# W2 of seven experts cast to bf16 in DRAM during attention, the work of a unit reordered, and a third Gelu bank, in a transformer layer with a mixture of experts

**Trace summary.** One profiled execution on the slowest core, in us unless ns is written; L12 is line 12 of the kernel. 1 busy time (PEld: TensorE's weight loads), 2 busy tenths in 40 slices (PEclk: granted clock), 3 DMA queues, 4 the chain that ended last, 5 costly groups with the idle time before them and its releaser, 6 DMA issues.

```text
span 1441.7 us, 31433 instructions; the slowest of 8 cores (1408.8 to 1441.7 us)
## 1 busy us (share of the span) xinstructions
PE 1171.6 (81%) x10099; PEld 635.0 (44%) x10099; DVE 739.1 (51%) x1602; ACT 612.0 (42%) x1877; POOL 402.9 (28%) x343
## 2 busy tenths in 40 slices
PE   3799999889999989923887997989978899888910
PEld 1333233322332322313665665656656667566700
DVE  4665866684553745473645544454443444432238
ACT  1345566756678778641222222222222222222327
POOL 2000000100010000123464445645445464543400
PEclk9999999999999999856999999999989999999965
DMA  9903112211061415427987868979688796949267
GB/s 206 165 9 97 65 63 81 80 68 34 35 136 42 111 53 136 102 88 225 298 229 214 257 174 266 277 228 285 191 265 233 229 273 197 306 96 278 35 192 300
DMA packets 76362, 238.64 MB, mean 166 GB/s; under 512 B 29936, under 2 KB 33392, under 8 KB 60656
## 3 DMA queue, kind: packets, MB, share of 16 engines
q1 hardware_dynamic: 36224, 187.70, 39.1%
q0 software_dynamic: 39984, 48.93, 19.0%
HBM read 756.34 MB, written 53.22 MB: 562 GB/s over the span
## 4 chain that ended last, share of the span: by engine, by line
PE 59%; DMA 20%; issue 6%; DVE 6%; DVEq 3%; ACT 3%; POOL 2%; ACTq 0%; POOLq 0%; SPq 0%
PE pb L818 14%; PE pb L830 13%; PE pb L629 8%; PE pb L685 6%; PE pb L712 5%; DMA W2a<-w,idx 5%; DMA W1b<-w,idx 4%; PE pb L638 4%; DMA W2b<-w,idx 3%; PE pb L717 3%; PE pb L648 3%; DMA W1a<-w,idx 3%; DMA WV<-wv 2%; DVEq L986 2%; ACT slab L876 1%
## 5 line engine op out<-in xcount | busy, mean ns | idle before, releaser
L876 ACT ACTIVATE slab<-pb 128x512 bf16<-128x512 f32 (+3 forms) x896 | 316.1, 478 | 187.1 <-PE pb L685 185.4
L967 ACT ACTIVATE hT<-pb,b1p 128x128 bf16<-128x128 f32 x624 | 176.6, 371 | 510.4 <-PE pb L818 508.6
L830 PE MATMUL pb<-W2b,hT 128*128 128x512 bf16 x640 | 148.8, 393 | 18.8 <-DMA W2b<-w,idx 18.8
L520 POOL DMA_INDIRECT tab<-dat,posi x24 | 24.3, 1014 | 488.4 <-DVE posi L1075 485.1
L830 PE MATMUL pb<-W2a,hT 128*128 128x512 bf16 x640 | 145.7, 387 | 15.6 <-DMA W2a<-w,idx 15.6
L712 PE MATMUL pb<-slab,VS 128*64 128x512 bf16 (+3 forms) x640 | 125.8, 380 | 12.5 <-DVE slab L1157 10.6
L717 PE MATMUL pb<-slab,FS 128*64 128x512 bf16 (+3 forms) x640 | 118.6, 359 | 0.0
L818 PE MATMUL pb<-zTa,W1a 128*128 128x128 bf16 x1536 | 97.3, 226 | 21.3 <-DMA W1a<-w,idx 7.1
L830 PEld LDWEIGHTS pb<-W2b,hT 128*128 128x128 bf16 x640 | 63.4, 101 | 95.9 <-issue 29.4
L818 PEld LDWEIGHTS pb<-zTa,W1a 128*128 128x128 bf16 x1536 | 92.7, 102 | 28.4 <-issue 26.9
L830 PEld LDWEIGHTS pb<-W2a,hT 128*128 128x128 bf16 x640 | 62.5, 99 | 90.5 <-issue 22.4
(11 more groups left out here) (276 smaller groups left out, 1759.5 us busy)
## 6 DMA issues: line engine op xcount, KB each, us to landing
wst<-w SPq DMA_DIRECT2D x112, 1024.0 KB
x1f<-x1d SPq DMA_DIRECT2D x4, 2048.0 KB
accf<-accd SPq DMA_DIRECT2D x8, 1024.0 KB, 15.3
y<-accf SPq DMA_DIRECT2D x16, 512.0 KB, 6.5
xt<-x SPq DMA_DIRECT2D x15, 512.0 KB, 4.6
x1d<-xt SPq DMA_DIRECT2D x14, 512.0 KB, 2.8
accd<-at SPq DMA_DIRECT2D x12, 512.0 KB, 3.0
xr<-x SPq DMA_DIRECT2D x10, 512.0 KB, 4.5
```

Source lines behind the costliest of these rows:

```text
L830: r = e.matmul(PB[2 * (u % 2) + hs][:, :], hT[u % 2][:, fc * 128:(fc + 1) * 128], W2s[h][:, fc * 1024 + hs * 512:fc * 1024 + hs * 512 + 51 ...
L876: r = e.activation(slab[it % 4][:, hp * 512 + a0:hp * 512 + a1], PB[2 * (it % 2) + hp][:, a0:a1], AF.Exp, bias=float(bias), scale=0.125)
L967: e.activation(hT[u % 2][:, fc * 128:(fc + 1) * 128], PB[bk][:, c0:c0 + 128], AF.Gelu, bias=b1[:, n:n + 1], scale=1.0).then_inc(s_ge, 1)
```

**Timings so far.**

| what | value |
|---|---|
| median time of 3 runs | 1439.25 us (1439.22 to 1449.96) |
| the profiled execution's own time | 1443.24 us |
| span of the profiled core, the slowest | 1441.7 us |
| spans of the 8 cores | 1408.8 to 1441.7 us |
| PE busy | 1171.6 us (81%) |
| DVE busy | 739.1 us (51%) |
| first expert matmul (L818) starts | 673.34 us |
| last group of expert matmuls (L830) starts, and lasts | 1369.01 us, 7.07 us |
| mean busy share of the DMA engines, 260 to 450 us (attention) | 0.26 |
| the same, 900 to 1060 us (experts) | 0.85 |
| loaded in a run: 16 pieces `wst` | 1024.0 KB each |

**Computes.**

```python
def attn(x):                                  # x: [8, 2048, 1024], one of the 8 per core
    q, k, v = heads(x @ Wq), heads(x @ Wk), heads(x @ Wv)        # 16 heads of 64
    s = q @ k.T / 8 + slope[h] * (key_position - 2047)           # causal mask
    return merge(softmax(s) @ v) @ Wo

def moe(x):                                   # E = 8 experts, top 2 of them for each token
    z = layernorm(x, ln_g, ln_b)
    w = top2_weights(softmax(z @ rW + rb))    # the two weights are normalised to sum 1
    hid = gelu(z @ W1[e] + b1[e])             # W1: [8, 1024, 2048], f32
    outs = hid @ W2[e] + b2[e]                # W2: [8, 2048, 1024], f32
    return x + sum_e(outs * w[e])

x = x + layernorm(attn(layernorm(x)))
x = x + layernorm(moe(x))
```

**Change tried.**

- During attention GpSimd issues 56 DMAs from DRAM to DRAM, one in every fourth step from step 16 on, each of which reads 1 MB of W2 of experts 1 to 7 as f32 and writes it as bf16 (`w2b`). In the experts' part W2 of a run is loaded as bf16 straight into place, in four DMAs of 1 MB; only W1 goes through `wst` and VectorE, in 8 pieces over five units.
- GpSimd's order in a unit: both halves of W2 (once all matmuls of the unit before are done), the list, the adding, b2, the tokens, both halves of W1 for the next unit (once all W1 matmuls of this one are done). Both halves of a matrix share a semaphore.
- VectorE's order: sums of the unit before, turned tokens, casts.
- TensorE turns the next unit's tokens after a quarter of the W1 matmuls, and the Gelu has three banks (4, 5, 7) instead of two.
- At the start of the experts' part the stores of `u` and the first loads of weights wait for the first gathers of tokens.
- The layout of W1 and W2 in DRAM and the row indices change accordingly; those parts of the diff are left out here.

```diff
-NPC = 16
+NPC = 8
+GB = (4, 5, 7)
...
+    w2b = dscr("w2b", [(E - 1) * 256, 8192], BF16)
...
+        def rows_of(w, e_):
+            return bass.AP(tensor=w.tensor, offset=e_ * 128 * 16384, ap=[[16384, 128], [1, 16384]])
...
+            for u in range(2):
+                e.wait_ge(s_zg[u], 16)
...
-            e.wait_ge(s_idx, 1)
+            e.wait_ge(s_zg[2], 16)
             for r in range(1, NRUN):
                 for k in range(NPC):
                     n = NPC * (r - 1) + k
                     if n >= 3:
                         e.wait_ge(s_cv, n - 2)
-                    src = w1_in if k < 8 else w2_in
-                    r0 = r * 256 + (k % 8) // 4 * 128
-                    e.dma_start(out=wst[n % 3][:, :], in_=src[r0:r0 + 128, k % 4 * 2048:k % 4 * 2048 + 2048]
+                    e.dma_start(out=wst[n % 3][:, :], in_=rows_of(w1_in, r)[:, k * 2048:k * 2048 + 2048]
                                 ).then_inc(s_ws[n % 3], 16)
+                    if k % 2:
+                        if k == 1 and r == 1:
+                            e.wait_ge(s_cw, 16 * 56)
+                        if k == 1 and r >= 2:
+                            e.wait_ge(s_m2, 16 * CAP * (r - 1))
+                        j = k // 2
+                        e.dma_start(out=W2s[r % 2][:, j * 4096:(j + 1) * 4096],
+                                    in_=rows_of(w2b, r - 1)[:, j * 4096:(j + 1) * 4096]).then_inc(s_w2l[r % 2], 16)
...
+                if it >= 16 and it % 4 == 0 and ncast < 56:
+                    e.wait_ge(s_sc, 2 * it + 1)
+                    r0 = 32 * ncast
+                    e.dma_start(out=w2b[r0:r0 + 32, :], in_=w2_in[256 + r0:288 + r0, :], max_dma_last_dim=4096
+                                ).then_inc(s_cw, 16)
+                    ncast += 1
...
-            def w_gather(u, q):
-
+            def w1_gather(u):
                 h = u // CAP % 2
-                e.wait_ge(s_h if q < 2 else s_m2, 16 * (u - 1) + 8 * (q % 2 + 1))
-                src = w1_in if q < 2 else w2_in
-                dst = W1s[h] if q < 2 else W2s[h]
-                col = (1 + q % 2) * NU + u
-                e.indirect_dma_start(out=dst[:, (q % 2) * 8192:(q % 2 + 1) * 8192], out_offset=None, in_=src,
-                                     in_offset=bass.IndirectOffsetOnAxis(idx[:, col:col + 1], 0),
-                                     bounds_check=last_w, oob_is_err=False).then_inc(s_wg[h][q], 16)
+                e.wait_ge(s_h, 16 * u)
+                for q in range(2):
+                    col = (1 + q) * NU + u
+                    e.indirect_dma_start(out=W1s[h][:, q * 8192:(q + 1) * 8192], out_offset=None, in_=w1_in,
+                                         in_offset=bass.IndirectOffsetOnAxis(idx[:, col:col + 1], 0),
+                                         bounds_check=last_w, oob_is_err=False).then_inc(s_wg[h][0], 16)
+
+            def w2_gather(u):
+                h = u // CAP % 2
+                e.wait_ge(s_m2, 16 * u)
+                for q in range(2):
+                    col = (1 + q) * NU + u
+                    e.indirect_dma_start(out=W2s[h][:, q * 8192:(q + 1) * 8192], out_offset=None, in_=w2_in,
+                                         in_offset=bass.IndirectOffsetOnAxis(idx[:, col:col + 1], 0),
+                                         bounds_check=last_w, oob_is_err=False).then_inc(s_wg[h][1], 16)
...
             list_gather(0)
-            e.wait_ge(s_zs, 16 * 16)
-            z_gather(0)
-            e.wait_ge(s_idx, 1)
+            e.wait_ge(s_idx, 2)
             for u in range(1, 4):
                 list_gather(u)
-            z_gather(1)
-            list_gather(4)
-            z_gather(2)
-            u_stored(e)
+            e.wait_ge(s_zs, 16 * 16)
+            for u in range(3):
+                z_gather(u)
+            for u in range(4, 6):
+                list_gather(u)
+            z_gather(3)
             for u in range(NU):
-                n = u + 1
-                same = n if n < NU and n % CAP else None
-                if u + 5 < NU:
-                    list_gather(u + 5)
+                if u % CAP:
+                    w2_gather(u)
+                if u + 6 < NU:
+                    list_gather(u + 6)
+                if u == 1:
+                    u_stored(e)
+                if u >= 1:
+                    y_scatter(u - 1)
                 if u % CAP:
                     b2_gather(u)
-                if same:
-                    w_gather(same, 0)
-                    w_gather(same, 1)
-                if u >= 1:
-                    y_scatter(u - 1)
-                if u + 3 < NU:
-                    z_gather(u + 3)
-                if same:
-                    w_gather(same, 2)
-                    w_gather(same, 3)
+                if u + 4 < NU:
+                    z_gather(u + 4)
+                if (u + 1) % CAP:
+                    w1_gather(u + 1)
...
             def turn(u):
                 e.wait_ge(s_zg[u % 4], 16 * (u // 4 + 1))
-                if u >= 2:
-                    e.wait_ge(s_te, u - 1)
+                if u >= 1:
+                    e.wait_ge(s_te, u)
                 for cc in range(8):
-                    r = e.transpose(pbf(6 + u % 2)[:, cc * 128:(cc + 1) * 128], zg[u % 4][:, cc * 128:(cc + 1) * 128],
-                                    ident)
+                    r = e.transpose(pbf(6)[:, cc * 128:(cc + 1) * 128], zg[u % 4][:, cc * 128:(cc + 1) * 128], ident)
                 r.then_inc(s_t, 1)
 
-            def loaded(u, q):
+            def loaded(u, w, q):
                 r, i = u // CAP, u % CAP
                 if i:
-                    e.wait_ge(s_wg[r % 2][q], 16 * ((CAP - 1) * (r // 2) + i))
+                    e.wait_ge(s_wg[r % 2][w], 32 * ((CAP - 1) * (r // 2) + i))
+                elif r and w == 0:
+                    e.wait_ge(s_cv, NPC * (r - 1) + 4 * (q + 1))
                 elif r:
-                    e.wait_ge(s_cv, NPC * (r - 1) + 4 * (q + 1))
+                    e.wait_ge(s_w2l[r % 2], 64 * ((r + 1) // 2))
                 else:
-                    e.wait_ge(s_w0[q], 32)
+                    e.wait_ge(s_w0[2 * w + q], 32)
...
-                        loaded(u, fc // 8)
-                    if n >= 8 and n % 4 == 0:
-                        e.wait_ge(s_ge, n - 4)
-                    bk, c0 = 4 + n // 4 % 2, n % 4 * 128
+                        loaded(u, 0, fc // 8)
+                    if fc == (4 if u else 12) and u + 1 < NU:
+                        turn(u + 1)
+                    if n >= 12 and n % 4 == 0:
+                        e.wait_ge(s_ge, n - 8)
+                    bk, c0 = GB[n // 4 % 3], n % 4 * 128
                     for cc in range(8):
                         w0 = (fc // 4) * 4096 + cc * 512 + (fc % 4) * 128
                         r = e.matmul(PB[bk][:, c0:c0 + 128], W1s[h][:, w0:w0 + 128],
                                      zT[u % 2][:, cc * 128:(cc + 1) * 128], start=(cc == 0), stop=(cc == 7))
                     r.then_inc(s_h, 1)
-                if u + 1 < NU:
-                    turn(u + 1)
                 if u >= 2:
                     e.wait_ge(s_ye, 2 * (u - 1))
                 for fc in range(16):
...
+                        loaded(u, 1, fc // 8)
...
             def casts(u):
-
                 run, i = u // CAP + 1, u % CAP
-                if run >= NRUN or i >= 4:
+                if run >= NRUN:
                     return
-                if i == 0 and run >= 2:
-                    e.wait_ge(s_m2, 16 * CAP * (run - 1))
-                for k in range(4 * i, 4 * i + 4):
+                for k in range(NPC):
+                    if k * CAP // NPC != i:
+                        continue
+                    if k == 0 and run == 1:
+                        u_stored(e)
+                    if k == 0 and run >= 2:
+                        e.wait_ge(s_m2, 16 * CAP * (run - 1))
                     n = NPC * (run - 1) + k
-                    dst = W1s[run % 2] if k < 8 else W2s[run % 2]
                     e.wait_ge(s_ws[n % 3], 16 * (n // 3 + 1))
-                    e.tensor_copy(dst[:, k % 8 * 2048:k % 8 * 2048 + 2048], wst[n % 3][:, :]).then_inc(s_cv, 1)
+                    e.tensor_copy(W1s[run % 2][:, k * 2048:k * 2048 + 2048], wst[n % 3][:, :]).then_inc(s_cv, 1)
...
-            tokens(0)
-            e.wait_ge(s_b1a, 16)
-            biases(0)
-            for u in range(1, 3):
-                tokens(u)
-            turned(0)
-            tokens(3)
-            tokens(4)
-            u_stored(e)
-            for u in range(NU):
+            def sums(u):
                 r, i = u // CAP, u % CAP
-                casts(u)
-                if u + 1 < NU:
-                    turned(u + 1)
-                if u + 1 < NU // 4:
-                    biases(u + 1)
                 e.wait_ge(s_b2r[r % 2], 16 * (r // 2 + 1))
                 if i:
                     e.wait_ge(s_b2g[r % 2], 16 * ((CAP - 1) * (r // 2) + i))
@@ -1416,8 +1431,25 @@
                 e.drain()
```

(49 more changed lines are left out.)

**Effect.** Change in run time: +5.2%.

| | before | changed |
|---|---|---|
| median time | 1439.84 us | 1542.86 us |
| ratio | | 1.0516, 95% interval 1.0434 to 1.0599 |
| profiled execution's own time | 1443.24 us | 1514.62 us |
| spans of the 8 cores | 1408.8 to 1441.7 us | 1457.6 to 1513.1 us |

The kernel became 5% slower, where 3% faster was forecast. The ratio compares undisturbed executions, which took 1514.62 and 1518.72 us; the median has two disturbed ones in it.

The account below looks back on a forecast made before the run. The experts' part was taken to run at TensorE's pace (588 us for 40 units) plus waits; -10 -35 -34 +35 and 0 to 5, about -42, plus some 8 us of halting saved, gave 1390 us, range 1338 to 1435.

Parts of the forecast that it names:

- waits for W1: Experts' part: W1 halves asked for 7.5 us before need cost 60 to 90 us against some 25 now, loss 35 to 65.
- waits for W2: Experts' part: W2 gathers come first in a quiet time, so most of the W2 waits, 34 us, should go.
- Gelu bank, and pauses without a name: Experts' part: a third bank should return 18.6 us and about as much in short unnamed pauses, some 35 us in all.
- PE's own work in the experts' part: Experts' part: some 8 us of halting inside W2 matmuls saved.
- start of the experts' part: Start of the experts' part: keeping it free for the first gathers is worth about 10 us.
- attention: Attention: its casting DMAs find the DMA engines a quarter busy and should cost 0 to 5 us.
- the low end: Experts' part, W1 waits: of a loss of 35 to 65 us, 35 was taken because the weight stream is thinner.
- The strongest rival in the prediction: Experts' part: late W1 gathers cost 4 to 5 us per gathering unit, 130 to 160 in all; slower by over 1%: 0.10.

**Why the prediction was wrong.**

It forecast 1390 us, and the kernel took 1514.62 us in the profiled execution, 1.0516 times the time before. One term, the waits for W1, was far too small: with what it measured on the slowest core in its place the sum gives 1453 us, a loss. A second, for the Gelu's banks, was far too large, and the slow clock after a wait was left out. The terms, against what they measured (us; "slowest core" sets core 7 after against core 1 before; the time after the last W2 matmul, which changed by 1.1 us at most, has no row):

| term | forecast | slowest core | mean of 8 cores |
|---|---|---|---|
| waits for W1 | +35 | +98.1 | +79.1 |
| waits for W2 | -34 | -34.4 | -30.8 |
| Gelu bank, and pauses without a name | -35 | -6.8 | -1.1 |
| PE's own work in the experts' part | -8 | +22.0 | +12.1 |
| start of the experts' part | -10 | -10.8 | -9.7 |
| attention | 0 to +5 | +4.3 | +9.3 |
| whole | -50 | +71.4 | +59.4 |

**The cause of the loss.** In the changed kernel GpSimd asks for both halves of the next unit's W1 at the end of its order for a unit, behind the adding of the sums, b2 and the tokens' gather, and not before the unit's last W1 matmul. PE then waits for W1 103.5 to 121.9 us a core, against 22.1 to 54.0 us before. With W1's gathers put back to their early place and conditions, and all the rest of the change kept, the waits were 33 to 56 us and the kernel took 0.984 of the time before. The kernel before with late W1 gathers alone took 1.024 of its time. The gathers copy nothing here: without them the software queue moved 78.25 MB, with them 78.29 MB. So what PE waits for is that they are handed over and land.

**The step that failed.** The prediction named the late W1 gathers as a loss and priced them at 2 to 3 us in each of 32 units, 60 to 90 us of waits, and then took the low end, a loss of 35 us, since the stream of weights is thinner. Measured were 27 to 29 waits of 3.7 to 4.5 us on a core, 114.6 us as a mean, 79 us more than before. The mechanism was right and its size was not. A landing of 9 to 11 us from the end of the W1 matmuls was right as a mean: on the four cores on which PE makes no pauses without a named cause ("cores without pauses" below) the second half was handed over 2.3 us after that end and landed 7.7 us later, 10.1 us in all. Two things were not. PE had other work for 6.9 us and not for 7.5, since the change had also moved the turning of the tokens out of that stretch. And one price was taken for all units, where the wait was 7.5 us in the second of the five units of a run and 1.5 to 3.6 us in the other three that gather. Before the gather for the second unit the adding of 0.5 MB and, in six of the eight runs, five 1 MB loads had just been handed over, and the second half took 12.0 us to land. These 8 units make 60 of the 114.6 us. GpSimd's order worked through the queues more than through the time of issue: with the pair of gathers moved ahead of the adding and nothing else undone, the second half was handed over 0.1 us sooner as a mean, landed after 9.0 us and not 12.0 in those units, and the ratio went from 1.052 to 1.011. With the halves on their own conditions but in the late place the ratio was 1.048, no gain that can be told. What stood before W1 in GpSimd's order, above all a tokens' gather that waits for VectorE, held the first half back by 1.9 us at most and 0.3 us as a mean.

**The thinner stream did not help.** The mean load fell (a DMA share of 0.61 instead of 0.76 from 740 to 1380 us, on the slowest core of each), but the landing did not: the second half of a late W1 gather took 7.7 us to land as a mean, and 7.4 us in the kernel before with late gathers, where a run's stream is 16 MB and not 12. At the start of a run of experts the hardware queue handed over five 1 MB loads just before W1 was asked for, and there the empty gather needed 11.7 us from its issue to its landing. A mean share says nothing on what stands in the queues at the moment of a request. So the low end of the range had no ground. The Trainium skill ("DMA: Bandwidth & Descriptors", section "Queues, rings and completion order") says that a DMA's semaphore increment is a strongly ordered write, which lands only after every earlier write of that DMA engine, across its queues. By that rule an empty gather waits for the weights already under way in another queue, and the 11.7 us agree with it; no run here separates it from other sharing of the engines.

**The slow clock was left out.** After a wait of 7 to 9 us the first 32 W1 matmuls took 3.57 us instead of 1.95 us: the granted clock was 0.50 there, 1.2 GHz, after 9 us of waiting, where it had been 2.4 GHz. In 13 to 18 of the 40 units on a core these 32 matmuls took over 2.9 us, against 3 to 10 units before, and on the slowest core they took 24 us more in all. The prediction had no term for it. Its -8 us for halting W2 matmuls did come: they spanned 282.9 us after, waits left out, and 294.5 us before.

**W2's waits did go, but not for the reason given.** 34 us of W2 waits were forecast to vanish because W2 is gathered in a quiet time, and they read 0.0 after. They were hidden: W2's gathers landed while PE waited for W1. When W1's gathers were taken away altogether, waits for W2 of 41.5 to 59.1 us a core came up on the cores without pauses. With W1 early they were 4.3 to 8.9 us, but waits for W1 still stood beside them: both together fell from 74.5 us to 54.7 us on the cores without pauses, so some 20 of the 34 us were to be had. That the term came out in its full size was luck.

**The Gelu term was oversized.** It was read from the slowest core, where 18.6 us of bank waits stood beside 11.9 us of pauses without a name, and was doubled to 35 us for these. Four of the eight cores had 0.0 to 2.6 us of bank waits before the change, so a third bank could save nothing there. On the others the bank waits went away, and the pauses without a name did not: 7.2 us as a mean before, 18.8 us after. They belong to four of the cores and not to the bank.

**Attention and the start.** The casts were put at 0 to 5 us. In attention they cost 9.3 us, though the DMA engines had been a quarter busy; the kernel before with the casts alone ended attention 7.8 us later, with a ratio of 1.0087. The freer start of the experts was put at about 10 us and gave 9.7 us. The step on the start was right, and the two cancel.

**The other side was seen.** The strongest rival in the prediction was late W1 gathers at 4 to 5 us a unit, ending near 1460 us. The mechanism was this one. Slower by over 1% was given 10%. Its waits, 130 to 160 us, were more than the 114.6 us measured, and its time was still 55 us too low, since it counted the Gelu term in full and left out the slow clock.

What stays open is the source of the pauses. They come almost only on the four cores of one die, about every 0.8 us within the W1 matmuls, last 0.2 to 1.3 us, and are on the core that sets the time. PE's own work also grew by 18 us on these four cores (cores 0 to 3 before, 4 to 7 after), and by 6 us on the others. The slowest core was 29.4 us above the mean span after, 17.4 us before. They were longest, 27 to 62 us a core, where W1 was not gathered at all, and no run here isolates them.

**What to carry to other kernels.**

Where an engine issues requests in a fixed order, price a moved request by what it stands behind, in that order and in the queues at that moment, and unit by unit rather than as a mean: here a gather that copies nothing cost 77 us of the experts' part by its place and condition, as a mean of eight cores, and half of its waits came in 8 of 32 units. Read the waits of all cores before a term goes into the sum, as the slowest core's may be its own. And a wait that disappears behind a larger one was not removed: ask what comes up when the larger one is gone.

**What was not expected of the hardware.**

- An indirect DMA whose rows are all out of bounds, so that it copies nothing, landed 2.1 to 14.1 us after its issue in the changed kernel (second half of W1, cores without pauses): 12.0 us as a mean in the first gather of a run of experts, just behind the large loads, and 5.0 us in the last.
- GpSimd took 1.4 to 3.3 us (median 2.3) for a tokens' gather beside VectorE's casts from f32 to bf16 and 0.9 to 1.5 us (median 1.0) without them. This agrees with the Trainium skill ("SBUF — State Buffer", section "Who interferes with whom"), by which a cast in a two-port mode and GpSimd block each other.
- DRAM to DRAM casts of 1 MB every four steps delayed attention by 8 to 9 us, where the share of the DMA engines rose from 0.26 to 0.76 between 260 and 450 us.
